# Router logits and ranks in the input chain's PSUM banks, shared expert's first chunks behind the back-transposition

### What does this kernel compute?

```python
h = layernorm(x) * (1 + ca) + sa
x = x + ga * attn(h)              # in-projection, conv, selective scan over 16 states, gated MLP
h = layernorm(x) * (1 + cb) + sb
shared = (gelu(h @ w1s) * (h @ w2s)) @ w3s
logits = h @ Wg                   # 8 experts
idx = argmax(logits, axis=-1)
final = 0
for e in range(8):
    y = (gelu(h @ W1[e]) * (h @ W2[e])) @ W3[e]
    final = final + where((idx == e)[:, None], y, 0.0)
out = x + gb * (shared + final)
```

### What does the change do?

The logits and the ranks leave the output chain's banks `CW` and go to the input chain's banks `AW`, with the semaphores `logit_full` and `rank_full`; the logits wait until the input chain's last use of `AW` has been read (`a_relu`), and the input chain's first two uses of a group wait for the router's readings (`c_eq`, `c_counts`). On TensorE the first two chunks of the shared expert stand directly behind the back-transposition, the logits behind them, and the ranks in step 13. On VectorE the slots move from step 12 to step 14, between the scan and the fourth product of the expert, and the one-hot choice stays in step 12. On GpSimd the scatter moves from step 13 to step 15.

```diff
--- before.py
+++ after.py
@@ -73,7 +73,7 @@
             "pool_setup", "dve_setup", "zeros_out", "silu_c", "silu_ct_ps", "silu_ct", "mod_ps",
             "gate_ps", "gate_read", "exp_a",
 
-            "a0_full", "a1_full", "c0_full", "c1_full",
+            "a0_full", "a1_full", "c0_full", "c1_full", "logit_full", "rank_full",
 
             "a_dve", "a_act", "a_mv", "a_rstd", "a_shift", "a_xn", "a_h", "a_sq", "a_ln", "a_rms", "a_hn", "a_xpad", "a_conv",
             "a_zs", "a_silu", "a_proj_copy", "a_proj_ms", "a_proj_rs", "a_dtn", "a_dtnt",
@@ -220,8 +220,7 @@
         C_FREED = [("c_sq", 1, 1), ("c_ln", 1, 1)]
         for k in range(1, FC + 1):
             C_FREED += [("c_silu", FC, k), ("c_prod", FC, k)]
-        C_FREED += [("c_scaled", 1, 1), ("x2_ready", 1, 1), ("c_h2t", 1, 1), ("c_h2tok", 1, 1), ("c_eq", 1, 1),
-                    ("c_counts", 1, 1)]
+        C_FREED += [("c_scaled", 1, 1), ("x2_ready", 1, 1), ("c_h2t", 1, 1), ("c_h2tok", 1, 1)]
         for k in range(1, FC + 1):
             C_FREED += [("c_gelu", FC, k), ("c_sprod", FC, k)]
         C_FREED += [("c_gated", 1, 1)]
@@ -243,8 +242,8 @@
 
         A_XNT, A_SSQ, A_X, A_Z, A_PROJ, A_DTT, A_DT = 0, 1, 2, 4, 6, 7, 8
 
-        C_OUT, C_SSQ, C_FFN, C_DOWN, C_OGT, C_N2T, C_BACK, C_LOGIT, C_RANK, C_SHARED_FFN, C_SHARED = (
-            0, 1, 2, 10, 11, 12, 13, 14, 15, 16, 24)
+        C_OUT, C_SSQ, C_FFN, C_DOWN, C_OGT, C_N2T, C_BACK, C_SHARED_FFN, C_SHARED = (
+            0, 1, 2, 10, 11, 12, 13, 14, 22)
 
         def chained(eng, name, per_group):
 
@@ -466,7 +465,7 @@
             def body(g, q, has_a, has_c):
                 for n in range(NS):
                     product(g, n, not has_a and n == NS - 1)
-                    if has_c and n == 13:
+                    if has_c and n == 15:
                         c_scatter(g - 1)
 
             pool.wait_ge(s["zeros_out"], 16)
@@ -539,6 +538,7 @@
 
             def a_xnt(j):
                 pe.wait_ge(s["a_xn"], j + 1)
+                positive(pe, s["c_eq"], j - 2)
                 w = a_take(A_XNT, j)
                 for t in range(TG):
                     last = pe.transpose(w[:, t * P:(t + 1) * P], xn[:, t, :], ident[:, :])
@@ -546,6 +546,7 @@
 
             def a_ssq(j):
                 pe.wait_ge(s["a_sq"], j + 1)
+                positive(pe, s["c_counts"], j - 2)
                 mm(a_take(A_SSQ, j)[:, :], ones[:, :], sq_a, start=True, stop=True).then_inc(s["a1_full"], 1)
 
             def a_in(j, first):
@@ -632,19 +633,22 @@
                     last = pe.transpose(w[:, t * P:(t + 1) * P], h2_t[:, t * P:(t + 1) * P], ident[:, :])
                 last.then_inc(s["c1_full"], 1)
 
-            def c_logit(j):
-                w = c_take(C_LOGIT, j)
+            def c_logit(j, stages):
+
+                pe.wait_ge(s["c_h2t"], j + 1)
+                pe.wait_ge(s["a_relu"], H * stages)
+                w = AW[0]
                 for t in range(TG):
                     last = mm(w[:, t * NE:(t + 1) * NE], h2_t[:, t * P:(t + 1) * P], w_route[:, :], start=True, stop=True)
-                last.then_inc(s["c0_full"], 1)
+                last.then_inc(s["logit_full"], 1)
 
             def c_rank(j):
 
                 pe.wait_ge(s["c_onehot"], j + 1)
-                w = c_take(C_RANK, j)
+                w = AW[1]
                 oh = onehot[:, :, :].rearrange("p t e -> p (t e)")
                 mm(w[:, 0:TG * NE], tri[:, :], oh, start=True, stop=True)
-                mm(w[:, TG * NE:2 * TG * NE], onesb[:, :], oh, start=True, stop=True).then_inc(s["c1_full"], 1)
+                mm(w[:, TG * NE:2 * TG * NE], onesb[:, :], oh, start=True, stop=True).then_inc(s["rank_full"], 1)
 
             def c_shared(j):
                 pe.wait_ge(s["c_sprod"], j * FC + FC)
@@ -709,11 +713,11 @@
                 elif n == 10:
                     a(a_dtbc_t), total(2)
                 elif n == 11:
-                    a(a_dt), total(2), c(c_n2t), c(c_logit), c(c_back)
+                    a(a_dt), total(2), c(c_n2t), c(c_back)
                 elif n == 12:
-                    c(c_rank), c(c_expert, 0, 0), total(2)
+                    c(c_expert, 0, 0), c(c_expert, 1, 0), c(c_logit, ja + 1 if has_a else G), total(2)
                 elif n == 13:
-                    c(c_expert, 1, 0), c(c_expert, 0, 1), c(c_expert, 1, 1), total(2), c(c_expert, 0, 2)
+                    c(c_expert, 0, 1), c(c_expert, 1, 1), c(c_rank), total(2), c(c_expert, 0, 2)
                 elif n == 14:
                     c(c_expert, 1, 2), c(c_expert, 0, 3), total(2), c(c_expert, 1, 3)
                 elif n == 15:
@@ -1199,8 +1203,8 @@
 
             def c_onehot(j):
 
-                filled(dve, "c", C_FREED, C_LOGIT, j)
-                lg = CW[0][:, 0:TG * NE].rearrange("p (t e) -> p t e", t=TG)
+                dve.wait_ge(s["logit_full"], j + 1)
+                lg = AW[0][:, 0:TG * NE].rearrange("p (t e) -> p t e", t=TG)
                 link_c(j, dve.tensor_reduce(lmax[:, :], lg, AX, ALU.max))
                 dve.tensor_tensor(eq[:, :, :], lg, over_e(lmax[:, :]), ALU.is_equal).then_inc(s["c_eq"], 1)
                 dve.wait_ge(s["c_eq"], j + 1)
@@ -1210,8 +1214,8 @@
 
             def c_slots(j):
 
-                filled(dve, "c", C_FREED, C_RANK, j)
-                dve.tensor_copy(counted[:, :, :, :].rearrange("p k t e -> p (k t e)"), CW[1][:, 0:2 * TG * NE])\
+                dve.wait_ge(s["rank_full"], j + 1)
+                dve.tensor_copy(counted[:, :, :, :].rearrange("p k t e -> p (k t e)"), AW[1][:, 0:2 * TG * NE])\
                     .then_inc(s["c_counts"], 1)
                 dve.wait_ge(s["c_counts"], j + 1)
                 w = counted
@@ -1279,8 +1283,6 @@
                     c(c_expert_product, 2 * (n - 13))
                 if has_scan:
                     scan(g, n)
-                if n == 12:
-                    c(c_onehot)
                 if n == 0:
                     a(a_stats)
                 elif n == 1:
@@ -1300,11 +1302,11 @@
                 elif n == 10:
                     c(c_stats), c(shift, mv_c, rstd_c, "c")
                 elif n == 12:
-                    c(c_slots)
+                    c(c_onehot)
                 elif n == 13:
                     c(c_expert_product, 1), a(a_u, qa)
                 elif n == 14:
-                    c(c_expert_product, 3)
+                    c(c_slots), c(c_expert_product, 3)
                 elif n == 15:
                     c(c_base)
```

### What does the profiler show before the change?

One profiled execution on the slowest core, in us unless ns is written; L12 is line 12 of the kernel. 1 busy time (PEld: TensorE's weight loads), 2 busy tenths in 40 slices (PEclk: granted clock), 3 DMA queues, 4 the chain that ended last, 5 costly groups with the idle time before them and its releaser, 6 DMA issues.

```text
span 1028.3 us, 10482 instructions
## 1 busy us (share of the span) xinstructions
PE 790.4 (77%) x2407; PEld 386.3 (38%) x2408; DVE 738.8 (72%) x992; ACT 471.2 (46%) x844; POOL 396.0 (39%) x275
## 2 busy tenths in 40 slices
PE   4428579778887988697789679887977647988992
PEld 3213234333433443343334234433333324555551
DVE  4269999689968996997699699969975232444445
ACT  1566647537453756375465637563442312222220
POOL 2015554344425452543454254526533041233231
PEclk9958989798967988898979789889979778999996
DMA  7034443324323342334334324314463001111105
GB/s 202 0 105 121 127 123 101 88 74 120 99 67 90 106 104 56 109 91 105 69 106 101 85 74 120 101 52 122 122 203 119 1 28 39 33 36 33 33 26 171
DMA packets 68145, 91.59 MB, mean 89 GB/s; under 512 B 7104, under 2 KB 30992, under 8 KB 68112
## 3 DMA queue, kind: packets, MB, share of 16 engines
q1 hardware_dynamic: 65552, 85.98, 31.5%
q0 software_dynamic: 2560, 5.27, 1.4%
HBM read 82.81 MB, written 8.41 MB: 89 GB/s over the span
## 4 chain that ended last, share of the span: by engine, by line
PE 47%; DVE 23%; issue 15%; ACT 10%; DMA 1%; POOL 1%; SPq 1%; DVEq 1%; ACTq 0%; POOLq 0%
PE bank L668 9%; PE bank L596 8%; PE bank L745 7%; DVE hs L1257 7%; DVE bx L1248 6%; PE bank L759 4%; ACT da L955 3%; PE bank L654 3%; PE bank L579 2%; PE bank L586 2%; DVE a_or_experts L1125 2%; PE bx L752 2%; PE bank L556 2%; DVE prod_c L1173 1%; SPq L305 1%
## 5 line engine op out<-in xcount | busy, mean ns | idle before, releaser
L453 POOL TENSOR_TENSOR hc<-hs,bcs 128x1024 f32<-128x1024 f32 x128 | 300.9, 2351 | 436.5 <-DVE bx L1248 435.1
L668 PE MATMUL bank<-hc,ident 128*128 128x512 f32 x512 | 272.1, 667 | 33.6 <-POOL hc L453 33.4
L1257 DVE TENSOR_TENSOR_SCAN hs<-da,bx 128x1024 f32<-128x1024 f32 x128 | 292.4, 2284 | 4.8
L668 PEld LDWEIGHTS bank<-hc,ident 128*128 128x128 f32 x512 | 105.3, 214 | 183.0 <-issue 118.8
L955 ACT ACTIVATE da<-dt,neg_a 128x510 f32<-128x510 f32 x256 | 164.2, 708 | 13.5 <-DVE hs L1257 9.3
L1248 DVE TENSOR_TENSOR bx<-keep,bcs 128x1024 f32<-128x1024 f32 x128 | 157.3, 1229 | 7.3 <-issue 3.6
L498 POOL DMA_INDIRECT ys_rows<-hs,row_idx x40 | 39.0, 975 | 110.4 <-ACT number L1028 85.2
L917 ACT ACTIVATE act_c<-bank 128x512 f32<-128x512 f32 x64 | 38.2, 597 | 91.6 <-PE bank L596 90.2
L1173 DVE TENSOR_TENSOR prod_c<-act_c,bank 128x512 f32<-128x512 f32 x64 | 43.6, 682 | 50.5 <-ACT act_c L917 28.0
L1357 DVE COPY da<-bx 128x512 f32<-128x512 f32 x40 | 27.7, 692 | 56.9 <-PE bx L752 56.7
L1027 ACT ACTIVATE hs<-bx 128x128 f32<-128x128 f32 x40 | 11.1, 277 | 111.3 <-PE bx L741 111.3
(11 more groups left out here) (213 smaller groups left out, 1056.5 us busy)
## 6 DMA issues: line engine op xcount, KB each, us to landing
bcs<-bc_rows SPq DMA_DIRECT2D x128, 512.0 KB, 4.7
a_or_experts<-in_L_ffn_W SPq DMA_DIRECT2D x16, 256.0 KB, 5.8
hs<-xs_rows SPq DMA_DIRECT2D x40, 64.5 KB, 1.8
x_all<-in_L_attn_hidden_states SPq DMA_DIRECT2D x8, 256.0 KB, 5.4
bcs<-in_L_ffn_W SPq DMA_DIRECT2D x8, 256.0 KB, 4.1
keep<-ys_rows SPq DMA_DIRECT2D x8, 256.0 KB, 4.5
out<-x_all SPq DMA_DIRECT2D x8, 256.0 KB, 3.6
ys_rows<-hs,row_idx POOLq DMA_INDIRECT x40, 2.2
```

The costliest lines, as they stand in the source:

```text
L453: pool.tensor_tensor(hc[:, n % RING_P], hs[:, n % RING_H], bcs[:, n % RING_C, 1].unsqueeze(1).broadcast_to([P, H, GT]), ALU.mult)\
L668: last = mm(Y[h][:, :], ident[:, :], hc[:, n % RING_P, h, :], start=False, stop=(n == NS - 1))
L1257: dve.tensor_tensor_scan(hs[:, n % RING_H].rearrange("p h t -> p (h t)"), da[:, n % RING_A].rearrange("p h b t -> p (h b t)"), bx[:, :], 0 ...
```

### What were the times without the change?

| what | before |
|---|---|
| time, median of 3 runs | 1033.66 us (1031.31 to 1034.08) |
| time of the profiled execution | 1030.29 us |
| its span | 1028.3 us |
| TensorE matmul busy | 790.4 us, 77% |
| VectorE busy | 738.8 us, 72% |
| ScalarE busy | 471.2 us, 46% |
| GpSimd busy | 396.0 us, 39% |
| chain that ended last | PE 47%, DVE 23%, issue 15%, ACT 10% |

### What did the forecast say?

It took ScalarE's queue to bound the chain up to the first Gelu product, then VectorE. It summed 1033.7 + 7.7 - 0.5 = 1040.9 us and predicted 1040 us, range 1028 to 1046.

### Did it help?

Slower: a run takes 1.4% more time than it did.

The changed kernel took 1045.86 us (median of 4 runs, 1043.75 to 1052.56) beside 1032.49 us for the kernel before (1030.94 to 1034.08): a ratio of 1.0143, 95% interval 1.0121 to 1.0165. By the medians it is 13.4 us slower, by the ratio 14.8 us.

The account below looks back on a forecast made before the run.

Parts of the forecast that it names:

- ScalarE's gain of 0.9 us a group: Second half of a group: back-transposition no longer behind the logits, so token copy and ScalarE's later work move 0.9 us forward.
- The one-hot choice stays inside VectorE's idle time: Logits wait for the input chain's last reads; one-hot moves to about 488, still within VectorE's 4.75 us idle.
- The slots cost 2.0 us a group: Slot arithmetic, 2.68 us, moves behind step 14's scan, ahead of the fourth product; less 0.64 us idle, adds 2.0 us.
- the 0.64 us: VectorE's only idle time in the packed stretch, ahead of the fourth product, subtracted from the slots' 2.68 us.
- The sum, seven times 1.1 us less 0.5 us: Slots' 2.0 less ScalarE's 0.9 us, 1.1 a group; seven groups about +7.7, earlier Gelu in last tail -0.5 us.
- the later scatter just fits: Last group's tail: slots come later, but GpSimd waits 7.88 us for tail rows, so the scatter still fits.
- The strongest way to the other side: Slots absorbed by other waits, only ScalarE's 0.9 us remains, seven times: 1027 us; chance of faster 0.24.
- Putting the first expert chunks early brings nothing: Shared expert's first chunks on TensorE: no gain in itself, since the Gelu waits for ScalarE, not TensorE.

### Why was the prediction wrong?

The main cause of the measured 13.4 us is that the router's slot arithmetic, which had lain in free time, and with it GpSimd's scatter, which needs the slots, went to places where they hold up others. The largest net part is the scatter: with it moved from step 13 to step 15 alone, the kernel before took 1039.4 us instead of 1031.4 us. GpSimd's products of the next group come late behind it. VectorE's copy of the group's modulation rows, 0.15 us long, waits 2.08 us for one of them in four groups, and a scan input waits 2.95 us in a fifth. The slots' own cost, less what the earlier Gelu brought, came to 3.7 us, and TensorE's lower clock at the down product to 3.0 us.

- **ScalarE's gain of 0.9 us a group: right.** With the back-transposition ahead of the logits, the way from the copy of the transposed rows to the first Gelu took 10.77 us instead of 11.66 us. In the seventh group, which has no input chain beside it, the Gelu came 1.7 us earlier and the first product 3.1 us.
- **The one-hot choice stays inside VectorE's idle time: right.** In the fourth group it waited 8.80 us for the logits, and it and the scan input behind it were done 1.32 us before the first product could start.
- **The slots cost 2.0 us a group in the packed stretch between the first and the fourth expert product: right in kind, a little large.** The stretch grew from 10.61 to 12.36 us, 1.75 us. It held 0.9 us of slack and not the 0.64 us that the prediction read ahead of the fourth product: where TensorE's clock was full, with the back-transposition alone put first, the stretch took 9.70 us, and 9.70 + 2.67 us of slots is what it takes now. That the slots lay in free time before and do not now was shown by making them about 2.6 us longer in each group: +3.5 us in the kernel before, +33 us in the changed one.
- **The sum, seven times 1.1 us less 0.5 us for the stretch after the last group, 7.2 us: the part that it priced came to +3.7 us,** 13.2 us for the slots less 9.5 us for the earlier Gelu, the last group included.
- **The step that failed: the scatter was priced only after the last group, where "the later scatter just fits".** There it did fit (2.15 us of GpSimd's 7.88 us of idle time were left), but its move within the seven other groups was given no price. At the group's turn, where VectorE goes from the output chain's last sum to the next group's first scan input, it took away a wait for a GpSimd product (0.7 to 3.1 us, part of it hidden) and made new waits behind the turn; on balance +8.0 us by itself, of which 3.4 us are a longer stop of VectorE at the loop's jump whose reason is open. GpSimd's program holds a product back until the next scan input is done; a scatter of 4.8 us in front of the product undoes that. The rows for it were there: in the kernel before, the residual sum behind the scatter took 2.65 us, and 0.69 us in the last group.
- **TensorE's clock was not priced either: +3.0 us.** TensorE stands idle 2.0 to 4.1 us ahead of the down product instead of 0.8 us. In two of eight groups the granted clock was then about 0.7 and the stretch took 1.4 to 1.6 us more; that the longer idle time brought the lower clock is argued and not shown, for in six groups with 2.6 to 3.6 us of it the clock stayed full.
- **The strongest way to the other side, 0.9 us seven times, 1027 us: undersized.** With the back-transposition put first and nothing else moved the kernel took 1020.7 us instead of 1032.6 us. In five of the first six groups the granted clock over the 5.5 us from the first product on is 1.00 instead of 0.69, and there the stretch to the fourth product is another 0.9 us shorter. TensorE's gap ahead of the second chunk is 1.03 to 1.85 us in these five and 3.97 us in the other, the fifth, where the clock fell; the Gelu came early there too, so it does not set the gap alone. "Putting the first expert chunks early brings nothing" was said of an engine seen as waiting only. No run moved the chunks alone, so what they bring stays open.

That the measured 1045.9 us lies inside 1028 to 1046 us is luck: the priced part came to half of its forecast, and some 10 us for which the sum had no term made up for it.

Putting the scatter back to step 13 in the changed kernel gave 1047.0 us, no gain, because it then waits for the late slots there and its products meet another VectorE copy. The two moves therefore do not add like separate costs: the +8.0 us is the scatter's price in the kernel before, and the same waits are in the trace of the changed one.

### What carries over to other kernels?

Before moving work that is small and off the path, look at what is idle where it lies: the same slot arithmetic was almost free in front of an engine's long wait and cost 1.75 of its 2.67 us a group in a packed stretch further on, where each microsecond added to it counted in full and more. When a GpSimd queue gets a new item, follow every later item in that queue and see which VectorE copies and two-input operations it will now meet; such a wait hides in a long duration, not in idle time, so compare one operation's durations across groups. A gap in TensorE's work can cost more than its length when the clock is low behind it: read the granted clock of the stretch behind the gap, and of the stretch ahead of it.

### What was not expected of the hardware?

A copy of 128 x 12 values waits for a whole 128 x 1024 product on GpSimd (2.23 us instead of 0.15 us), while products with one input in PSUM start beside it without a wait (two of them in 1.26 us, with the copy moved to ScalarE).

VectorE's jump at the end of the loop's body does not always take the same time. From the branch to its queue's next instruction it took 2.89 and 2.69 us in the kernel before and 3.25 and 4.47 us in the changed kernel, without a wait that the profile shows; VectorE was idle for 1.86 and 1.77 us of it before, where the slow residual sum still ran, and for 3.04 and 4.26 us after. At the turns without a jump there is no such gap in either kernel. With the scatter alone moved to step 15 VectorE was idle 4.31 and 4.27 us there. The Trainium skill, "Runtime: NRT & Kernel Launch", section "Instruction fetch mechanics", says that a taken branch whose target is not in the pages of instructions at hand waits for a fetch by DMA. The gap at the jump alone agrees with it; why it is longer with the later scatter was not tried, and stays open.
